# Block states of a linear recurrence: sums over 128 tokens replaced by sums over quarters of 32 tokens

**Profiler page.** The page is one execution under the profiler, slowest core; times in us unless marked ns, Lnnn a source line. Parts: engine busy times, 40 slices in busy tenths (PEclk is TensorE's granted clock), DMA queues, the critical chain, the costliest instruction groups (busy, mean ns, idle before and its releaser), DMA issues. The chain is left out here.

```text
span 2979.5 us, 50557 instructions
## 1 busy us (share of the span) xinstructions
PE 2855.3 (96%) x19924; PEld 1688.1 (57%) x19924; DVE 1883.1 (63%) x4159; ACT 1189.0 (40%) x2323; POOL 811.3 (27%) x887
## 2 busy tenths in 40 slices
PE   6999999996999999999997599999999999999998
PEld 3454555543555555555554366666666666666665
DVE  6566666665556556555656576676676767666663
ACT  6343344433433223323322444444454444444441
POOL 2444443433125334334434111101111111111100
PEclk9999999998999999999998799999999999999999
DMA  4000101001423223222222332322232322223221
GB/s 171 29 17 41 43 29 43 15 15 50 186 74 110 83 78 115 76 85 97 90 68 79 115 84 81 82 73 83 71 100 65 92 76 64 72 67 85 71 44 15
DMA packets 72443, 218.45 MB, mean 73 GB/s; under 512 B 14048, under 2 KB 14896, under 8 KB 67472
## 3 DMA queue, kind: packets, MB, share of 16 engines
q1 hardware_dynamic: 36240, 124.62, 11.8%
q0 software_dynamic: 26752, 73.83, 10.3%
q10 hardware_dynamic: 9216, 16.78, 1.5%
HBM read 175.30 MB, written 42.34 MB: 73 GB/s over the span
## 5 line engine op out<-in xcount | busy, mean ns | idle before, releaser
L2049 PE MATMUL e_bank<-e_w,e_hh 128*128 128x512 f16 x3072 | 725.5, 379 | 1.7 <-DVE e_ys L2149 1.4
L2005 PE MATMUL e_bank<-e_xs,e_w 128*128 128x256 f16 x5376 | 655.1, 274 | 15.5 <-DVE e_pre L2178 9.7
L2005 PEld LDWEIGHTS e_bank<-e_xs,e_w 128*128 128x128 f16 x5376 | 527.4, 98 | 150.5 <-DVE e_pre L2178 10.3
L2049 PEld LDWEIGHTS e_bank<-e_w,e_hh 128*128 128x128 f16 x3072 | 299.9, 98 | 285.0 <-DVE e_ys L2149 3.3
L2215 POOL DMA_INDIRECT out_dram<-e_ys,e_give x64 | 101.5, 1586 | 632.1 <-DVE e_ys L2149 618.1
L2137 DVE CAST e_hh<-e_hf 128x512 f16<-128x512 f32 x256 | 109.2, 427 | 152.5 <-ACT e_hf L2107 89.6
L887 POOL TENSOR_TENSOR c_acc<-c_acc,c_lagged 128x448 f32<-128x448 f32 (+6 forms) x224 | 170.8, 762 | 120.5 <-DVE c_lagged L783 105.3
L2139 DVE TENSOR_TENSOR e_hh<-e_hf,e_hh 128x512 f16<-128x512 f32 x256 | 177.3, 693 | 8.8
L86 PE MATMUL a_bank<-a_wk,a_ct 128*128 128x512 f16 x768 | 176.1, 379 | 0.0
L86 PE MATMUL a_bank<-a_wv,a_ct 128*128 128x512 f16 x768 | 175.9, 379 | 0.0
L86 PE MATMUL a_bank<-a_wo,a_ot 128*128 128x512 f16 x768 | 171.0, 379 | 0.7 <-DVE a_ot L1638 0.7
(11 more groups left out here) (277 smaller groups left out, 4906.2 us busy)
## 6 DMA issues: line engine op xcount, KB each, us to landing
e_stage<-in_experts_dram SPq DMA_DIRECT2D x128, 512.0 KB, 4.3
c_xt_in<-in_x_t_dram SPq DMA_DIRECT2D x8, 1024.0 KB, 7.6
c_x_in<-in_x_dram SPq DMA_DIRECT2D x8, 1024.0 KB, 4.9
cond_t<-c_prod_h SPq DMA_DIRECT2D x8, 1024.0 KB, 3.8
a_ct<-cond_t SPq DMA_DIRECT2D x32, 256.0 KB, 4.3
a_xr<-in_x_dram SPq DMA_DIRECT2D x32, 256.0 KB, 3.5
out_dram<-a_xo ACTq DMA_DIRECT2D x32, 256.0 KB, 2.0
tokens<-a_y ACTq DMA_DIRECT2D x32, 256.0 KB, 2.0
```

Of the source, the lines that this page charges most:

```text
L2005: last = pe.matmul(out, w1[:, j, a, c, w, :], xs[:, k, b, c, x, :], start=(start and n == 0), stop=(n == 5), skip_group_check=not start)
L2049: last = pe.matmul(bank[4 + q][:], hh[:, f % 4, a, q * P:q * P + P], w2[:, f, w, :], start=(f == 0 and i == 0), stop=(f == FC - 1 and i == 2))
```

**Starting point.**

| what | before |
|---|---|
| time, median of 3 runs | 2980.05 us (2979.5 to 2984.59) |
| time of the profiled execution, and its span | 2981.28 us, 2979.5 us |
| TensorE matmul, busy in the whole span | 2855.3 us (96%) |
| VectorE, busy in the whole span | 1883.1 us (63%) |
| one middle block of the conditioning stage (340 to 351 us): TensorE, VectorE, GpSimd busy | 11.00, 7.60, 7.71 of 11.00 us |
| state matmuls (line 470): count, busy, mean duration of one | 384, 100.0 us, 379 to 383 ns |
| blend products (line 791): count, median duration of one | 128, 691 ns |
| matmuls that spread the states (line 483): records, busy, median duration | 256, 34.1 us, 605 ns |

**Computes.**

```python
def causal_ema(b, tau_raw):
    alpha = jnp.exp(-jax.nn.softplus(tau_raw)).astype(b.dtype)
    def step(h, bt):
        h = alpha * h + bt
        return (h, h)
...
traces = jax.vmap(lambda tau, m: causal_ema(gated * m[..., None], tau))(tau_raws, jnp.moveaxis(mod, -1, 0))
blend_w = jax.nn.softmax(blend, axis=0)
temporal = jnp.einsum('dbtc,dc->btc', traces, blend_w)
gate = jax.nn.sigmoid(jnp.einsum('btc,ec->bte', temporal, Wtemp) + btemp)
```

**Patch.** The weights of the states (`decay_blk`) are cut off outside a window of tokens. In group `k` the first three sets of 32 columns hold the sums from the start of quarter `k` (32 tokens) to its piece boundaries. The fourth set holds what is carried between quarters: in group 0 the sum over tokens 0 to 63 (the state at the start of quarter 2), in group 1 over 0 to 31 (the start of quarter 1), in group 3 over 64 to 95; in group 2 it is empty. So each group needs 64 rows only, and the matmuls are given in two pairs, groups 0 and 3, then 1 and 2, each pair with its halves in turn on rows 0 to 63 and 64 to 127 of the array and each half in a bank of its own.

VectorE's blend products become five instead of four, since the carried rows of group 0 are written to group 2 of `state_w`, and a sixth operation adds the carried rows of group 2, decayed over 32 tokens, to those of group 3. The matmuls that spread the states take the carried rows with a decay counted from the quarter's start (`n_out`, `m_out`; 96 rows in quarter 0, which has no carry), and wait for that last operation.

```diff
--- before.py
+++ after.py
@@ -89,19 +89,34 @@
 
 
 
+def state_windows():
+
+
+
+
+    first, end = np.zeros(NL, int), np.zeros(NL, int)
+    for k in range(4):
+        for j in range(3):
+            first[4 * k + j], end[4 * k + j] = D * k, D * k + L * (j + 1)
+    first[3::4], end[3::4] = (0, 0, 64, 64), (64, 32, 64, 96)
+    return first, end
+
+
 def constant_tables():
     t = np.arange(P)
     s = t[:, None]
     n_ctx = t[None, :] - s
-    n_blk = np.repeat(L * np.arange(NL) - 1, D)[None, :] - s
+    first, end = (np.repeat(v, D)[None, :] for v in state_windows())
+    n_blk, m_blk = end - 1 - s, (s >= first) & (s < end)
     p32 = (t // D)[:, None]
-    n_out = np.arange(D)[None, :] - L * p32 + 1
+    n_out = np.arange(D)[None, :] - L * ((p32 + 1) % 4) + 1
+    m_out = (n_out >= 1) & ((n_out <= L) | (p32 == 3))
     parts = {
         "ident": np.eye(P),
         "n_lag": np.tile(np.arange(L), (P, 1)),
         "n_ctx": np.maximum(n_ctx, 0), "m_ctx": n_ctx >= 0,
-        "n_blk": np.maximum(n_blk, 0), "m_blk": n_blk >= 0,
-        "n_out": np.clip(n_out, 0, L), "m_out": (n_out >= 1) & (n_out <= L),
+        "n_blk": np.maximum(n_blk, 0), "m_blk": m_blk,
+        "n_out": np.maximum(n_out, 0), "m_out": m_out,
         "expert": np.tile(np.arange(8), (P, 2)),
         "choice": np.tile([0, 8], (P, 1)),
         "token": s,
@@ -325,6 +340,7 @@
         z_made, z_hi, soma_done, gate2_done = sem("z_made", CH), sem("z_hi", CH), sem("soma_done", CH), sem("gate2_done", CH)
         temp_hi, prod_hi = sem("temp_hi", CH), sem("prod_hi", CH)
         x_lo, ctx_lo, mod_pre, modt_hi, modt_lo = sem("x_lo"), sem("ctx_lo", G), sem("mod_pre"), sem("modt_hi"), sem("modt_lo")
+        carry_done = sem("carry_done", G)
         gated_lo, blk_done, state_done, lag_done = sem("gated_lo", G), sem("blk_done", G), sem("state_done", 4 * G), sem("lag_done", L * CH)
         z_lo, temp_done, temp_lo, prod_done, prod_lo = sem("z_lo", CH), sem("temp_done", CH), sem("temp_lo", CH), sem("prod_done", CH), sem("prod_lo", CH)
         st_done, mv_done, var_done, zn_done = sem("st_done", G), sem("mv_done", G), sem("var_done", G), sem("zn_done", G)
@@ -455,24 +471,31 @@
                 at += LAG_SIZE[j]
             last.then_inc(lag_mm.sem, 1)
 
-        def state(pe, i, b, k):
-            n = 4 * b + k
-            if n >= 2:
-                wait(pe, state_done, i, n - 1)
-            elif i == 0:
-                wait(pe, ctx_lo, 1, n + 1)
-            else:
-                wait(pe, zn_done, i - 1, 3 + n)
-            if k == 0:
+        QUARTERS = ((0, 3), (1, 2))
+
+        def states_of(pe, i, b, pair):
+
+            for n in (4 * b + 2 * pair, 4 * b + 2 * pair + 1):
+                if n >= 2:
+                    wait(pe, state_done, i, n - 1)
+                elif i == 0:
+                    wait(pe, ctx_lo, 1, n + 1)
+                else:
+                    wait(pe, zn_done, i - 1, 3 + n)
+            if pair == 0:
                 wait(pe, blk_lo, i, b + 1)
                 wait(pe, gated_lo, i, b + 1)
             for q, (a, w) in enumerate(PASSES):
-                last = pe.matmul(states[n % 2][:], blk_h[:, b % 2, a, cols(k)], gated_h[:, b % 2, w, :],
-                                 start=(q == 0), stop=(q == 2))
-            last.then_inc(state_mm.sem, 1)
+                for half, k in enumerate(QUARTERS[pair]):
+                    rows = slice(64 * half, 64 * half + 64)
+                    last = pe.matmul(states[half][:], blk_h[rows, b % 2, a, cols(k)], gated_h[rows, b % 2, w, :],
+                                     start=(q == 0), stop=(q == 2))
+                    if q == 2:
+                        last.then_inc(state_mm.sem, 1)
 
         def outputs(pe, i, b):
             wait(pe, state_done, i, 4 * b + 4)
+            wait(pe, carry_done, i, b + 1)
             if b >= 1:
                 wait(pe, y_copied, i, b)
             else:
@@ -480,7 +503,8 @@
                 if i == LAST:
                     wait(pe, temp_done, i - 1, CH)
             for k in range(4):
-                last = pe.matmul(y_bank[D * k:D * k + D, :], decay_out[:], state_w[:, k, :], start=True, stop=True)
+                rows = slice(0, 3 * D if k == 0 else P)
+                last = pe.matmul(y_bank[D * k:D * k + D, :], decay_out[rows, :], state_w[rows, k, :], start=True, stop=True)
             last.then_inc(y_mm.sem, 1)
 
         def z_transpose(pe, t, c, to):
@@ -545,13 +569,11 @@
                 if s >= 1:
                     outputs(pe, i, s - 1)
                 filler(pe, i, s, 1)
-                state(pe, i, s, 0)
-                state(pe, i, s, 1)
+                states_of(pe, i, s, 0)
                 lag_products(pe, i, s, 2)
                 filler(pe, i, s, 2)
-                state(pe, i, s, 2)
+                states_of(pe, i, s, 1)
                 lag_products(pe, i, s, 3)
-                state(pe, i, s, 3)
                 for n, c in enumerate(z_chunks(i, s)):
                     wait(pe, *((gated_lo, i, s + 1) if n == 0 else (z_made, i - 1, c)))
                     z_transpose(pe, i - 1, c, t_bank)
@@ -784,11 +806,27 @@
                                          blocks(gated[:, i % 2, c, :])[:, :, 0:L - j], ALU.mult, ALU.mult).then_inc(lag_done.sem, 1)
                 at += LAG_SIZE[j]
 
-        def vector_state(dve, i, b, k):
-            wait(dve, state_mm, i, 4 * b + k + 1)
-            if k == 0:
+        carried = slice(3 * D, P)
+
+        def blended(dve, k, rows, bank_of):
+            return dve.tensor_tensor(state_w[rows, k, :], bank_of[rows, :], blend_rows[rows, :], ALU.mult)
+
+        def vector_states(dve, i, b, pair):
+            n = 4 * b + 2 * pair
+            wait(dve, state_mm, i, n + 1)
+            if pair == 0:
                 wait(dve, y_mm, i, b)
-            dve.tensor_tensor(state_w[:, k, :], states[k % 2][:], blend_rows[:], ALU.mult).then_inc(state_done.sem, 1)
+                blended(dve, 2, carried, states[0])
+                blended(dve, 0, slice(0, 3 * D), states[0]).then_inc(state_done.sem, 1)
+                wait(dve, state_mm, i, n + 2)
+                blended(dve, 3, slice(0, P), states[1]).then_inc(state_done.sem, 1)
+            else:
+                blended(dve, 1, slice(0, P), states[0]).then_inc(state_done.sem, 1)
+                wait(dve, state_mm, i, n + 2)
+                blended(dve, 2, slice(0, 3 * D), states[1]).then_inc(state_done.sem, 1)
+                wait(dve, state_done, i, n)
+                dve.scalar_tensor_tensor(state_w[carried, 3, :], state_w[carried, 2, :], decay_out[carried, D - 1:D],
+                                         state_w[carried, 3, :], ALU.mult, ALU.add).then_inc(carry_done.sem, 1)
 
         def vector_z(dve, t, c):
             wait(dve, z_hi, t, c + 1)
@@ -834,12 +872,10 @@
                 dve.tensor_tensor(gated_h[:, s % 2, 1, :], t_bank[:], gated_h[:, s % 2, 0, :], ALU.subtract).then_inc(gated_lo.sem, 1)
                 vector_lags(dve, i, s, 0)
                 vector_lags(dve, i, s, 1)
-                vector_state(dve, i, s, 0)
-                vector_state(dve, i, s, 1)
+                vector_states(dve, i, s, 0)
                 vector_lags(dve, i, s, 2)
-                vector_state(dve, i, s, 2)
+                vector_states(dve, i, s, 1)
                 vector_lags(dve, i, s, 3)
-                vector_state(dve, i, s, 3)
                 for c in z_chunks(i, s):
                     vector_z(dve, i - 1, c)
                 vector_lags(dve, i, s, 4)
```

**Estimate beforehand.** TensorE was taken to bound the kernel where the change acts; 0.66 us less per block over three blocks of seven trips, 21 x 0.66 = 14 us, gave 2966 us, 8 times in 10 between 2948 and 2980.

**Outcome.** New time over old: 1.0041, so close to no change.

| what | before | after |
|---|---|---|
| time, median | 2980.14 us (2976.76 to 2984.59, 6 runs) | 2993.14 us (2991.68 to 2994.91, 6 runs) |
| ratio to before | | 1.0041 (95% interval 1.0031 to 1.0051) |
| span of the profiled execution | 2979.5 us | 2990.1 us |
| TensorE matmul busy in the span | 2855.3 us | 2835.1 us |
| VectorE busy in the span | 1883.1 us | 1948.2 us |

The kernel became slower by 13 us. TensorE has 20 us less of busy time and VectorE 65 us more.

A forecast was written before the change was run, and what follows sets the result against it.

The forecast's parts named there:

- TensorE bounds a middle block, and VectorE has slack: Middle block of the first stage: TensorE never idle over 10.97 us, VectorE working 7.6 of these 11 us.
- The halves run side by side and save 1.29 us per block: Twelve state products, about 2.58 us of TensorE per block, take half as pairs on disjoint row halves; about 1.29 us leaves.
- TensorE waits 0.63 us for the second pair: Second pair of quarters: VectorE's third product is done at 2.85 us, TensorE is there at 2.22, so it waits 0.63.
- A block then lasts 10.97 - 1.29 + 0.63 = 10.31 us: Middle block: old length less the packing's saving plus the wait for the second pair, 0.66 us less per block.
- The extra step of the carry lies off the path: VectorE's added carry operation: claimed off the path, since the outputs are taken a block later.
- The first block of a trip and the last trip taken as nil: No gain where VectorE comes late from normalisation or TensorE has little other work; 0.66 us counted for 21 blocks only.
- The way to the other side: Halves run one after another with breaks, TensorE saves nothing, 32 blocks gain about 0.4 us each: about 2993 us; slower 0.14.

**Why the prediction was wrong.**

The main cause: the change saves TensorE 0.87 us per block, net, but it gives VectorE two more operations per block, in a fixed order that sets the block once TensorE is shortened. With the packing kept and these two operations left out the kernel took 2956.2 us; with them it took 2993.1, and before the change 2980.1. So packing alone was worth 24 us and the two operations cost 37 us.

- **TensorE bounds a middle block, and VectorE has slack.** Right for the kernel before: TensorE without idle time, VectorE 7.56 of 10.97 us. But the slack was not free to be filled. 1.18 us of it is the turn-round through ScalarE's two copies at the end of each block, and it stayed at 1.18 us after the change.

- **The halves run side by side and save 1.29 us per block.** Right in kind, too large in size: six matmuls on 64 rows took 0.75 us where six on 128 rows took 1.29, and the block's twelve 1.51 us in place of 2.57, a factor of 1.70. Ahead of each packed pair TensorE also pauses for 0.1 us that it does not need ahead of full rows. With both pauses the saving is 0.87 us, and by just that the block fell, from 10.97 to 10.10 us, in the kernel with the packing and without the two operations. The Trainium skill, "TensorEngine Tiling (Array Packing)", section "Theoretical Speedup", gives up to 2x for a dimension of 64 or less; the trace agrees with the direction and stays under that bound.

- **TensorE waits 0.63 us for the second pair.** Right: 0.60 us in the trace, or 0.66 counted from start to start without the pause.

- **A block then lasts 10.97 - 1.29 + 0.63 = 10.31 us.** This is the step that failed; the block lasted 11.22 us. The sum followed TensorE up to the second pair and took the rest of the block as before; it never went round VectorE's own order. Along TensorE the block is 10.97 - 0.87 + 0.66 + 0.46 = 11.22 us: 0.42 us less saved than forecast, the wait as forecast, and a wait of 0.46 us for VectorE that no term held. It stands in the three lag matmuls, which took 1.10 us from their start to the next group in place of 0.64, since VectorE frees their bank late. Without the carry step they took 0.64 us again, and so they did with the low half's operand in PSUM. Along VectorE the block is 9.71 us of work instead of 7.56, and 1.51 us of waits. From the start of one operation to the start of the next, the added work is 0.67 us for the fifth product (1.92 in place of 1.25), 0.80 in the second pair with the carry step (2.10 in place of 1.30), and 0.61 of an operation that the change does not touch.

- **The extra step of the carry lies off the path.** Wrong. It is true that nothing waits for its result until a block later, but it holds VectorE for 0.75 us in a fixed order. With this step alone left out the kernel took 2980.9 us, 12 us less; in that run the low half of the previous trip's output, spoken of next, took 0.85 us in place of 1.29, so the 12 us are not the step's own time alone.

- **Not in the sum at all: the meeting with GpSimd.** The low half of the previous trip's output went from 0.69 to 1.29 us, because VectorE reached it just when GpSimd began its additions (343.42 and 343.32 us). Before, it ran between two of GpSimd's additions. With one of its two SBUF operands moved to PSUM it took 0.68 us beside the same additions, and the kernel 2987.4 us. The Trainium skill, "SBUF — State Buffer", section "Who interferes with whom", says that a VectorE instruction with two SBUF inputs contends with a GpSimd instruction that reads SBUF, and one with at most one SBUF input, outside the 2-port perf modes, does not; the traces agree, 1.29 against 0.68 us. It is a part of the loss, not the whole: 5.8 of 13 us. In the middle trips it decided the sign: with the operand in PSUM they took 84.79 us, against 84.95 before and 85.58 after the change, although VectorE's next operation with two SBUF operands still met GpSimd (1.07 us in place of 0.72).

- **The first block of a trip and the last trip taken as nil.** The forecast counted 21 of the 32 blocks and left these out; neither was nil. In the middle trips the step from the first block to the second went from 10.24 to 11.21 us, and from the last block to the next trip's first from 52.76 to 51.92. With packing alone such a trip took 81.45 us in place of 84.95: 3.50 us, four times 0.87 and not three times. The last trip lost 6.7 us (79.39 to 86.11), more than the seven others together (3.7 us). There TensorE has little other work to fill its time. With the two operations left out it took 81.02 us, so 5.1 of the 6.7 us went with them; the other 1.6 us came with the packing, although VectorE's work was then nearly that of before. TensorE's granted clock was lower in the trip's first two blocks, 0.65 and 0.81 after the change and 0.67 and 0.77 with packing alone, against 0.85 and 1.00 before; what the clock makes of it was not separated.

- **The way to the other side.** Its time, 2993 us, came out, but not its reason: it had the halves running one after another. With the packing undone the kernel took 3011.8 us, so the halves do overlap. That the time agrees is luck. Short breaks there are: two pauses of 0.1 us, and 0.75 us for three rounds that take 0.64 us each time on full rows; together they are the 0.42 us of a block that the saving fell short. That the change of the array's form causes them was not tested by itself.

**What to carry to other kernels.**

When the engine that bounds a stage is made shorter, add up the work and the fixed waits of each other engine once round its own loop, and compare that sum with the new length; here 9.7 + 1.5 us stood against a target of 10.3. Of the 9.7 us, 0.6 was the meeting with GpSimd, which a sum over the rows of before could not hold; without it the sum is still 10.6 us (an estimate from these figures). An operation whose result nobody needs soon still costs its full time on an engine that runs in a fixed order, and on VectorE a product of 32 rows cost the same as one of 128 (697 and 684 ns). A shift in time can also bring two engines together that had missed each other: look for operations with two SBUF operands that slide under GpSimd's work.

**What the runs showed of the hardware.**

In the last trip, where TensorE stands still for a good part of the time, its granted clock was lower after the change than before, and lower in the first block in all four kernels of the experiments. The windows of the first two blocks of the last trip (start and end us, length, then busy time and count for TensorE, its weight loads, VectorE, ScalarE, GpSimd; then granted clock, DMA share, GB/s) in the kernel before:

```profile
651.43:662.80 11.37, 7.28 (x33) 3.56 (x32) 9.01 (x18) 2.89 (x5) 4.80 (x7) 0.85 0.01 1
662.80:673.87 11.07, 9.56 (x53) 4.33 (x53) 8.24 (x16) 4.42 (x8) 6.52 (x8) 1.00 0.00 0
```

and with the packing and four products:

```profile
626.36:638.18 11.82, 6.81 (x34) 3.17 (x32) 9.18 (x18) 2.90 (x5) 4.80 (x7) 0.67 0.00 0
638.18:650.83 12.65, 11.14 (x52) 4.33 (x53) 8.36 (x16) 4.52 (x8) 6.46 (x8) 0.77 0.00 0
```

VectorE's work is nearly the same here (17.54 against 17.25 us), and yet these two blocks took 24.47 us in place of 22.44. Full speed (1.00) is 2.4 GHz and 0.50 is 1.2 GHz, so a mean between them says that TensorE ran at the lower level for part of the window. With the packing undone and six operations the two windows had 0.75 and 1.00, so the first was lower than before without any packing. The runs do not show what set the clock, and they do not separate its share of the 2.0 us from that of the changed order in time.
